# Feed-forward of a two-layer block: the difference of a segment's ends on GpSimd, the output additions on DVE

## The edit

`rise` goes from DVE to GpSimd, which now waits for both ends of the tile. Everything behind it comes one step later (`part` and the line at n - 3, the sum and the high half at n - 4, the low half at n - 5), with five buffers in place of four. The outputs' additions go from GpSimd to DVE: for a pair of rows DVE does the two reads of PSUM, the two additions of the rounding constant, and two operations that subtract the constant and add x.

```diff
-        BUFS, LONG = 4, 6
+        BUFS, LONG = 5, 6
-        LAST, LAG = 5, 8
-        OUT_AT = FT + 5
+        LAST, LAG = 6, 9
+        OUT_AT = FT + 6
...
-                    if in_work(n - 3):
-                        total(n - 3)
+                    if in_work(n - 4):
+                        total(n - 4)
                     if in_work(n):
                         rounded(n)
-                    if in_work(n - 3):
-                        hi(n - 3)
+                    if in_work(n - 4):
+                        hi(n - 4)
...
             @block.gpsimd
             def _(pool):
-                def output(b):
-                    pool.wait_ge(s["out_r"], b + 1)
-                    nc.gpsimd.tensor_tensor(xs[:, b, :], out_n[b % 2][:, :], xs[:, b, :], ALU.add).then_inc(s["added"], 1)
-
-                for b in range(BATCH):
-                    output(b)
-                pool.wait_ge(s["added"], BATCH)
+                def rise(n):
+                    i = n % BUFS
+                    pool.wait_ge(s["left"], n + 1)
+                    pool.wait_ge(s["right"], n + 1)
+                    nc.gpsimd.tensor_tensor(t_right[i][:, :], t_right[i][:, :], t_left[i][:, :],
+                                            ALU.subtract).then_inc(s["rise"], 1)
+
+                for n in range(len(tiles)):
+                    rise(n)
...
-                def rise(n):
-                    i = n % BUFS
-                    dve.wait_ge(s["right"], n + 1)
-                    v.tensor_tensor(t_right[i][:, :], t_right[i][:, :], t_left[i][:, :],
-                                    ALU.subtract).then_inc(s["rise"], 1)
...
+                def rounded(b):
+                    t = out_n[b % 2][:, :]
                     dve.wait_ge(s["out"], b + 1)
-                    v.tensor_scalar(t, t, ROUND, ROUND, ALU.add, ALU.subtract).then_inc(s["out_r"], 1)
+                    v.tensor_scalar(t, t, ROUND, None, ALU.add).then_inc(s["out_r"], 1)
+
+                def added(b):
+                    dve.wait_ge(s["out_r"], b + 1)
+                    v.scalar_tensor_tensor(xs[:, b, :], out_n[b % 2][:, :], ROUND, xs[:, b, :], ALU.subtract,
+                                           ALU.add).then_inc(s["added"], 1)
+
+                def turn_out(b):
+                    output(b)
+                    output(b + 1)
+                    rounded(b)
+                    rounded(b + 1)
+                    added(b)
+                    added(b + 1)
...
-                    if in_work(n - 2):
-                        rise(n - 2)
                     if in_work(n):
                         segment(n)
-                    if in_work(n - 2):
-                        part(n - 2)
+                    if in_work(n - 3):
+                        part(n - 3)
                     if in_work(n):
                         distance(n)
-                    if in_work(n - 2):
-                        line(n - 2)
-                    if in_work(n - 4):
-                        lo(n - 4)
+                    if in_work(n - 3):
+                        line(n - 3)
+                    if in_work(n - 5):
+                        lo(n - 5)
```

More of the change, by code:

```diff
@@ L2414, in output @@
                                            ALU.mult, ALU.add).then_inc(s["out"], 1)
+                def rounded(b):
+                    t = out_n[b % 2][:, :]
                     dve.wait_ge(s["out"], b + 1)
-                    v.tensor_scalar(t, t, ROUND, ROUND, ALU.add, ALU.subtract).then_inc(s["out_r"], 1)
+                    v.tensor_scalar(t, t, ROUND, None, ALU.add).then_inc(s["out_r"], 1)
[10 more added lines that the diff above has]
+                    added(b + 1)
                 outputs = 0
                 for n in steps:
-                    if in_work(n - 2):
-                        rise(n - 2)
                     if in_work(n):
                         segment(n)
-                    if in_work(n - 2):
-                        part(n - 2)
+                    if in_work(n - 3):
+                        part(n - 3)
                     if in_work(n):
                         distance(n)
-                    if in_work(n - 2):
-                        line(n - 2)
-                    if in_work(n - 4):
-                        lo(n - 4)
+                    if in_work(n - 3):
+                        line(n - 3)
+                    if in_work(n - 5):
+                        lo(n - 5)
                     if n >= OUT_AT and (n - OUT_AT) % FT < CB // 2:
-                        for _ in range(2):
-                            output(outputs)
-                            outputs += 1
+                        outputs += 2
+                        turn_out(outputs - 2)
                 while outputs < BATCH:
-                    output(outputs)
-                    outputs += 1
+                    outputs += 2
+                    turn_out(outputs - 2)
 def kernel(**inputs):
```

## What the kernel has to compute

```python
def pwlin_gelu_basic(x, mantissa_bits_in, mantissa_bits_out):
    xq = float2fix(x, mantissa_bits_in)
    y = jnp.interp(xq, _PWL_X, _PWL_Y)       # 33 points on [-4, 4], 0.25 apart
    y = jnp.where(xq > 4.0, xq, jnp.where(xq < -4.0, jnp.float32(0.0), y))
    return float2fix(y, mantissa_bits_out)
h = jnp.einsum('bsd,df->bsf', x, w1) + b1    # 256 -> 1024
h = float2fix(h, MANT_BITS)
h = pwlin_gelu_basic(h, MANT_BITS, MANT_BITS)
h = float2fix(h, MANT_BITS)
out = jnp.einsum('bsf,fd->bsd', h, w2) + b2  # 1024 -> 256
return float2fix(out, MANT_BITS)             # then x = x + this
```

## The kernel as it stood

| what | value |
|---|---|
| time, median of 3 (lowest, highest) | 1433.26 us (1428.08, 1434.88) |
| the profiled execution: its time, its span | 1430.45 us, 1428.7 us |
| busy over the span: PE, DVE, ACT, POOL | 86%, 68%, 55%, 19% |
| from 1310 to 1345 us: DVE, ACT, PE busy of 35 us | 33.50, 32.95, 26.29 us |
| from 1345 to 1356 us: DVE, ACT, PE, POOL busy of 11 us | 10.70, 6.98, 6.34, 6.28 us |

### Profiler output for the unedited kernel

How to read it: one execution, slowest core, us unless ns; L and a number is a source line. 1 busy time by engine, 2 the same in 40 slices (tenths; PEclk the granted TensorE clock), 3 DMA queues, 4 the chain that set the end, 5 groups by cost and what they waited for, 6 DMA issues and landing times. The chain is left out here.

```text
span 1428.7 us, 34424 instructions
## 1 busy us (share of the span) xinstructions
PE 1225.1 (86%) x12080; PEld 911.1 (64%) x12081; DVE 976.0 (68%) x2192; ACT 782.2 (55%) x1988; POOL 264.7 (19%) x265
## 2 busy tenths in 40 slices
PE   2979688946698999994799999999999999976785
PEld 1746455625577888883467777777777777763565
DVE  5744374457886656664677777777777777847998
ACT  2466336644585445452355555555555555646885
POOL 0235214440550222222100000000000000000123
PEclk9989988976999999997799999999999999997897
DMA  7411211120688768785300000000000000000000
GB/s 218 134 30 46 68 47 41 46 64 23 205 239 292 238 219 258 245 259 121 109 2 12 12 13 11 11 11 11 11 11 11 11 11 0 2 1 1 14 14 26
DMA packets 56924, 110.56 MB, mean 77 GB/s; under 512 B 6074, under 2 KB 32836, under 8 KB 56468
## 3 DMA queue, kind: packets, MB, share of 16 engines
q1 hardware_dynamic: 50244, 100.88, 21.4%
q0 software_dynamic: 6576, 8.29, 3.5%
HBM read 48.96 MB, written 16.58 MB: 46 GB/s over the span
## 5 line engine op out<-in xcount | busy, mean ns | idle before, releaser
L2105 ACT ACTIVATE m_xn<-psum 125x336 f32<-125x336 f32 x256 | 116.2, 454 | 112.2 <-PE psum L2021 112.2
L2097 ACT ACTIVATE m_w_lo<-psum,a_max 112x375 f32<-112x375 f32 x256 | 148.5, 580 | 6.9 <-DVE a_max L2160 6.9
L2021 PEld LDWEIGHTS psum<-ident,m_w_lo 112*125 112x125 f32 x768 | 114.2, 188 | 39.2 <-DVE m_w_lo L2170 13.8
L2021 PE MATMUL psum<-ident,m_w_lo 112*125 112x112 f32 x768 | 130.9, 279 | 7.6 <-DVE m_w_lo L2170 5.6
L1637 ACT ACTIVATE m_xn<-psum,m_b 128x128 f32<-128x128 f32 x280 | 79.8, 369 | 93.1 <-PE psum L1566 90.2
L2160 DVE TENSOR_REDUCE a_max<-psum 112x2 f32<-112x750 f32 x128 | 118.9, 929 | 9.9 <-PE psum L2010 9.7
L2090 ACT ACTIVATE m_w_hi<-psum 128x375 f16<-128x375 f32 x128 | 62.7, 490 | 110.7 <-PE psum L1993 110.7
L2170 DVE TENSOR_SCALAR m_w_lo<-m_w_lo,a_recips 112x375 f32<-112x375 f32 x256 | 112.7, 442 | 5.0
L1936 POOL TENSOR_TENSOR a_base<-xs,a_bo 112x256 f32<-112x256 f32 x16 | 12.1, 759 | 527.8 <-DVE xs L2192 527.8
L2035 PE MATMUL psum<-m_xn,m_w_lo 125*64 125x112 f32 x1536 | 102.8, 269 | 6.4 <-DVE a_oT_lo L2180 4.6
L2035 PEld LDWEIGHTS psum<-m_xn,m_w_lo 125*64 125x64 f32 x1536 | 75.8, 138 | 43.2 <-issue 18.1
(11 more groups left out here) (295 smaller groups left out, 3271.9 us busy)
## 6 DMA issues: line engine op xcount, KB each, us to landing
m_raw<-m_w_hi SPq DMA_DIRECT2D x18, 512.0 KB
m_raw<-m_w_lo SPq DMA_DIRECT2D x18, 512.0 KB
xT_hi<-m_w_hi SPq DMA_DIRECT2D x17, 512.0 KB
xT_lo<-m_w_lo SPq DMA_DIRECT2D x17, 512.0 KB
a0h_vb<-a_v SPq DMA_DIRECT2D x16, 421.9 KB
m_w_hi<-m_w_in SPq DMA_DIRECT2D x26, 256.0 KB, 3.8
m_w_lo<-m_w_in SPq DMA_DIRECT2D x26, 256.0 KB, 3.5
a0kv_ctx<-ctx_in SPq DMA_DIRECT2D x16, 375.0 KB, 7.1
```

What stands on the lines that cost most here:

```text
L2021: last = nc.tensor.transpose(ps_pt[:, t * NQ:(t + 1) * NQ], p[:, t * KW:(t + 1) * KW], g.ident[0:NQ, 0:NQ])
L2097: nc.scalar.activation(pf[h % P_BUFS][:, :], psum[0:NQ, h % 4, 0:NK], ACT.Exp, bias=neg_max[h // 2 % 4][:, h % 2:h % 2 + 1], accum_out=sum ...
L2105: nc.scalar.activation(pT[h % T_BUFS][:, :], ps_pt, ACT.Copy).then_inc(s["p_out"], 1)
```

## A guess before measuring

The prediction took the last stage's loop of DVE's line and ScalarE's sum and rounding, 3.11 us a quiet step, to set the pace. Quiet steps +15, output steps +3, fill and tail +2 sum to +20 us: 1453 us, range 1440 to 1466.

## On the chip

Change in run time: +1.0%.

The changed kernel takes 1446.22 us (median; 1443.49 to 1448.65), beside 1431.79 us of the kernel before in the same comparison: 1.0102 times as long, 95% interval 1.0077 to 1.0126, so 14.4 us more.

A forecast was written before the change was run, and what follows sets the result against it.

The forecast's parts named there:

- The loop: Quiet steps, 3.11 us each: ScalarE's sum and rounding leave DVE a 1.07 us gap nearly hiding the difference; removing it shortens nothing.
- The exclusion: GpSimd and DVE exclude each other for a whole operation: GpSimd's addition 4.02 instead of 0.73 us, DVE's 0.96 instead of 0.62.
- How GpSimd gets in: Beside DVE's back-to-back work, GpSimd seems to get through only in DVE's first pause.
- The quiet steps: Low half plus difference fill 1.81 us of a 1.07 us gap: about 0.74 us more in some 20 steps, +15 us.
- the difference itself: 448 columns on GpSimd, estimated from 0.73 x 448/256 at 1.2 to 1.3 us; 1.26 used in the sum.
- the forecast's formula: Quiet step on DVE: low half 0.55 plus difference 1.26 us, against the gap of 1.07: about 0.74 us more.
- The output steps: Two additions of about 0.42 us join DVE, partly paid back: +0.5 us in six steps, +3 us.
- Fill and tail: One tile more in flight and the output additions at the tail: +2 us.
- The other side: GpSimd works mostly beside DVE's segment and PSUM reads; quiet step stays 3.11 us, time 1432 us; chance of same 0.12.
- A lower clock of TensorE: A TensorE that idles more may be granted a lower clock, which could make it worse; no size given.

## Review

### Why the direction was right and the size too large

**The main cause, as the runs show it.** The two engines can't work on the difference and on those of DVE's operations that read SBUF alone at the same time: the difference on GpSimd keeps DVE waiting some 0.94 us once in each quiet step (a step that works on tiles alone), and these waits make the kernel 14.4 us slower. With the difference alone put back on DVE the kernel took 1430.1 us, beside 1432.75 before. With a useless subtraction of the same shape added on GpSimd to that kernel it took 1446.8 us, although nothing waits for its result.

**The loop was read rightly.** The forecast said that taking the difference off DVE gains nothing, since sum and rounding on ScalarE leave DVE a gap of 1.07 us in which low half and difference were nearly hidden. With the difference put back on DVE the quiet step is 3.11 us, as before: the operation costs nothing there. And with the difference off DVE but only half of it done on GpSimd (the other half left out), where nearly all collisions fell into the gap, the quiet step was still 3.10 us: nothing was gained. In the changed kernel part of what DVE was spared shows as idle time: over the stage the segment waits 17.8 us for the rounding, and 6.9 us before.

**The exclusion was read rightly.** It came from one addition on GpSimd that took 4.02 us in place of 0.73, and from the DVE operation stretched to 0.96 us at its end. In the changed kernel line and low half are stretched from 0.62 to 1.55 us, by turns. The Trainium skill (SBUF — State Buffer, "Who interferes with whom") states that a DVE instruction with two SBUF inputs contends with a GpSimd instruction that reads SBUF. The trace agrees: in the quiet steps such an operation lasts 0.93 or 0.94 us more where the difference got in ahead of it.

**How GpSimd gets in was read wrongly.** The forecast let it wait for DVE's first pause, as the slow additions had done. In the quiet steps it waits only for the DVE operation that runs: the whole difference lasts 1.22 to 1.48 us, against 1.14 alone, and the next DVE operation waits, though it was ready. So the price isn't one delay of the same kind in each step. The collisions alternate, and the trace of the changed kernel shows how (start us, us):

```profile
1337.58 0.62 DVE L2397 TENSOR_TENSOR f_frac<-f_frac,f_left 128x448 f32<-128x448 f32 x1
1337.71 1.48 POOL L2361 TENSOR_TENSOR f_right<-f_right,f_left 128x448 f32<-128x448 f32 x1 [3.10 <-ACT f_right L2326]
1338.11 1.55 DVE L2402 SCALAR_TENSOR_TENSOR f_h_lo<-f_sum,f_h_hi 128x448 f16<-128x448 f32 x1
1340.81 1.22 POOL L2361 TENSOR_TENSOR f_right<-f_right,f_left 128x448 f32<-128x448 f32 x1 [1.63 <-ACT f_right L2326]
1340.96 1.55 DVE L2397 TENSOR_TENSOR f_frac<-f_frac,f_left 128x448 f32<-128x448 f32 x1
```

GpSimd's start follows the line by a constant chain on ScalarE (sum, rounding, high half, both ends): 2.62 us after the line's end in one step (1335.09 to 1337.71) and 2.61 in the next (1338.20 to 1340.81). The next line starts 2.49 us after that end when the low half ran freely (1337.58), and 2.76 us when it was held up (1340.96). So GpSimd asks 0.13 us after the line's start in one step, and the low half pays, with 0.28 us for the step; it asks 0.15 us ahead of it in the next, and the line pays, with 0.93 us. The mean is 0.61 us for a pair of such steps, and 0.55 over all quiet steps, as one of them stayed at 3.11 us, and two of those before, right behind output steps, had already lost 0.28 and 0.40 us to GpSimd's additions (3.39 and 3.51 us).

**The terms of the sum.** The quiet steps were forecast at 20 x 0.74 = 15 us; they measured 23 steps and 12.6 us, 0.55 each. The size that was off is the difference itself: scaled by its columns from an addition of 0.73 us it was put at 1.26 us, and it takes 1.14 alone, as a part of it does not grow with the columns (224 columns take 0.66). With 1.14 the forecast's formula, low half plus difference less gap, 0.55 + 1.14 - 1.07, gives 0.62 us, near the 0.61 of a pair of steps. That it agrees so well is luck: the formula puts every collision into the gap, while every other one met the line, and the steps lost 0.28 and 0.93 us. For the half difference, 0.66 us alone, it would give 0.14 us a step, and none was measured. The output steps were forecast at +3 us and measured +1.7. Fill and tail were forecast at +2 and measured +2.1 at the start and -0.85 at the end, where DVE's additions end sooner than GpSimd's did, together +1.2. In sum 20 us more, 1453 us, was forecast; 14.4 us more, 1446.2 us, was measured, inside the range of 1440 to 1466.

**The other side.** The strongest way to no loss was that GpSimd would work beside the segment and the reads of PSUM. Beside the reads it does: a difference issued at 1359.97, in an output step, ended at 1363.07, that is, its last 1.14 us lay mostly beside two reads of PSUM from 1362.00 on, which took 0.74 us for the pair, as in the kernel without any work on GpSimd in the stage (0.75). But in the quiet steps no such read is there. Beside the segment it does not, though the segment reads only one tensor from SBUF: where a difference reached into it, until 1367.54, the segment took 0.67 us in place of 0.39. The pair of additions of the rounding constant behind those two reads, with one tensor from SBUF each, took 0.76 us in place of 0.48.

```profile
1358.48 0.48 DVE L2415 TENSOR_SCALAR f_out<-f_out 112x256 f32<-112x256 f32 x2
...
1362.00 0.74 DVE L2409 SCALAR_TENSOR_TENSOR f_out<-psum,f_b 112x256 f32<-112x256 f32 x2
1362.66 0.76 DVE L2415 TENSOR_SCALAR f_out<-f_out 112x256 f32<-112x256 f32 x2
...
1364.16 3.38 POOL L2361 TENSOR_TENSOR f_right<-f_right,f_left 128x448 f32<-128x448 f32 x1 [1.09 <-ACT f_right L2326]
1367.11 0.67 DVE L2376 TENSOR_SCALAR f_seg<-f_round 128x448 f32<-128x448 f32 x1 [0.57 <-ACT f_round L2317]
```

A lower clock of TensorE, named as a risk, did not come in the quiet steps: the mean granted clock, between the two levels of 1.2 and 2.4 GHz, was 0.91 of full speed between 1310 and 1357 us in the changed kernel, and 0.90 between 1310 and 1345 before.

### What to carry to other kernels

Ask of an engine's operation whether it lies on the loop or in its gap before it is moved away: here 19.7 us of DVE's work were hidden, and taking them off DVE was worth nothing. An operation moved from DVE to GpSimd does not leave DVE if the two exclude each other: here DVE waits some 0.94 us for GpSimd's 1.14 us in place of doing 0.54 us itself. A delay costs only what exceeds the gap where it falls; half the operation on GpSimd (the other half left out) cost nothing, at 1432.7 us beside 1432.75 before, and the whole cost 14.4 us.

### What the runs showed that was not expected

GpSimd's wait for DVE has two faces. In the changed kernel's quiet steps, issued during a line or at the end of a distance, the difference got in at the next border between two DVE operations, after 0.08 to 0.34 us (1.22 and 1.48 less 1.14). Issued at 1359.97 during `part`, in an output step, it let three borders pass and took 3.10 us, about 1.96 of them waiting, until DVE came to its reads of PSUM. What decides between the two was not tried and stays open.
